# Moving a normalisation step and edge sums in VectorE's order, and a small addition from GpSimd to ScalarE

### What is the reference?

```python
# layer 0, per batch f
df = -(_grad(A0*f, rows) + _grad(A1*f, cols)) \
     + 0.5*(_grad2(B0*f, rows) + _grad2(B1*f, cols) + 2 mixed terms of B2*f)
x = maximum(f + df * dt[b], 0)
# layer 1
hidden = gelu(x @ down_W.T + down_b)
hidden = hidden @ expert_W[id[b]].T + expert_b[id[b]] + domain_emb[id[b]]
x = hidden @ up_W.T + up_b + x
mu, var = mean(x, -1), mean(square(x - mu), -1)
out = (x - mu) * rsqrt(var + 1e-5) * ln_gamma + ln_beta
```

### Which lines change?

The step `finish` of VectorE moves from ahead of the Ym product to between the u_ps product and the V product that reads its result. The edge sums move from ahead of `finish` to between the Ym product and the u_ps product that overwrites what Ym reads. The addition of D*eps to the sums of squares (128 x 2 elements), which GpSimd did ahead of the power, becomes an activation on ScalarE, placed one operation of the Relu kind behind the sums of squares.

```diff
@@ GpSimd
             def inverse_deviation(q, n):
 
-                pool.wait_ge(s["squares_done"], q * 2 + 2)
-                pool.tensor_tensor(out=var_eps[:, n, :], in0=squares[:, n, :], in1=d_eps[:, :], op=ALU.add).then_inc(s["ve_done"], 1)
                 pool.wait_ge(s["ve_done"], q + 1)
                 pool.tensor_tensor(out=rstd[:, n, :], in0=var_eps[:, n, :], in1=minus_half[:, :], op=ALU.pow).then_inc(s["rstd_ready"], 1)
@@ ScalarE
+            def above_zero(q, n):
+
+                act.wait_ge(s["squares_done"], q * 2 + 2)
+                act.activation(var_eps[:, n, :], squares[:, n, :], ACT.Identity, bias=d_eps[:, 0:1]).then_inc(s["ve_done"], 1)
+
             def body(b, k):
                 last = isinstance(b, int) and b == NB - 1
                 if known(b, 2):
                     statistics((b - 2) * 2 + 1, (2 * k + 1) % 4)
+                    late = ((b - 2) * 2 + 1, (2 * k + 1) % 4)
+                else:
+                    late = None
...
                 for c in range(CB):
                     act.wait_ge(s["x_ready"], b * CB + (c + 1))
                     act.activation(xT[:, c, 1:S - 1], x_ps[(c + k) % 2][:, 1:S - 1], ACT.Relu).then_inc(s["x_taken"], 1)
+                    if c == 0 and late:
+                        above_zero(*late)
                     if c == 0:
...
                         if known(b):
                             statistics((b - 1) * 2, (2 * (k - 1)) % 4)
+                    if c == 2 and known(b):
+                        above_zero((b - 1) * 2, (2 * (k - 1)) % 4)
                 if last:
 
                     statistics((b - 1) * 2 + 1, (2 * k + 3) % 4)
+                    above_zero((b - 1) * 2 + 1, (2 * k + 3) % 4)
...
             for q in range(2 * NB - 2, 2 * NB):
                 statistics(q, q % 4)
+                above_zero(q, q % 4)
@@ VectorE, row_terms
                 edge_products(h, ends)
                 dve.tensor_tensor(out=U[:, h, :, :], in0=u_ps[:, :, :], in1=c_xp[:, :, J], op=ALU.mult).then_inc(s["xp_done"], 1)
+                dve.tensor_tensor(out=Ym[:, h, :, 1:H], in0=u_ps[:, :, 0:H - 1], in1=c_ym[:, :, H * h:H * h + H - 1], op=ALU.mult).then_inc(s["ym_done"], 1)
                 dve.wait_ge(s["de_ready"], n + 1)
                 edge_columns(h)
+
+                dve.wait_ge(s["ym_done"], n + 1)
+                dve.tensor_tensor(out=u_ps[:, :, :], in0=u_ps[:, :, :], in1=c_xm[:, :, J], op=ALU.mult).then_inc(s["xm_done"], 1)
                 q = pair_of(b, k, h, 5)
                 if q:
                     finish(*q)
-                dve.tensor_tensor(out=Ym[:, h, :, 1:H], in0=u_ps[:, :, 0:H - 1], in1=c_ym[:, :, H * h:H * h + H - 1], op=ALU.mult).then_inc(s["ym_done"], 1)
-                dve.wait_ge(s["ym_done"], n + 1)
-                dve.tensor_tensor(out=u_ps[:, :, :], in0=u_ps[:, :, :], in1=c_xm[:, :, J], op=ALU.mult).then_inc(s["xm_done"], 1)
                 dve.wait_ge(s["d_done"], n + 1)
                 dve.wait_ge(s["edge_done"], n + 1)
                 dve.wait_ge(s["xm_done"], n + 1)
```

### What does the profiler show before the change?

The page is one execution under the profiler, slowest core; times in us unless marked ns, Lnnn a source line. Parts: engine busy times, 40 slices in busy tenths (PEclk is TensorE's granted clock), DMA queues, the critical chain, the costliest instruction groups (busy, mean ns, idle before and its releaser), DMA issues. The chain is left out here.

```text
span 635.6 us, 12357 instructions
## 1 busy us (share of the span) xinstructions
PE 592.8 (93%) x3667; PEld 440.2 (69%) x3667; DVE 595.4 (94%) x775; ACT 544.9 (86%) x1024; POOL 562.5 (89%) x493
## 2 busy tenths in 40 slices
PE   1897899999999999999999999999999999999994
PEld 0455777777777777777777777777777777777672
DVE  6998899999999999999999999999999999999965
ACT  0766989999999999999999999999999999999873
POOL 2288999999999999999999999999999999999951
PEclk9899999999999999999999999999999999999998
DMA  9968567766666677766666677666666777666452
GB/s 255 355 260 226 129 166 216 216 159 200 188 167 175 191 210 215 190 177 194 183 159 191 194 215 215 168 194 187 173 166 196 204 215 202 167 196 188 75 181 100
DMA packets 33911, 121.66 MB, mean 191 GB/s; under 512 B 3667, under 2 KB 5770, under 8 KB 29158
## 3 DMA queue, kind: packets, MB, share of 16 engines
q1 hardware_dynamic: 24208, 87.80, 36.9%
q0 software_dynamic: 9264, 33.05, 30.3%
q10 hardware_dynamic: 422, 0.60, 0.4%
HBM read 50.10 MB, written 38.31 MB: 139 GB/s over the span
## 5 line engine op out<-in xcount | busy, mean ns | idle before, releaser
L367 POOL TENSOR_TENSOR C<-f,W 128x1024 f32<-128x1024 f32 x63 | 159.1, 2525 | 4.1
L665 PE MATMUL x_ps<-wide,YmDYp 128*128 128x128 f32 x1008 | 143.0, 274 | 14.4 <-POOL YmDYp L374 11.2
L374 POOL TENSOR_TENSOR YmDYp<-u,c_yp 128x1020 f32<-128x1020 f32 (+1 forms) x63 | 149.5, 2374 | 0.0
L665 PEld LDWEIGHTS x_ps<-wide,YmDYp 128*128 128x128 f32 x1008 | 115.8, 140 | 38.0 <-POOL YmDYp L374 18.3
L697 PE MATMUL y_ps<-comb,hT 128*128 128x512 f32 x256 | 131.0, 593 | 0.8 <-ACT hT L551 0.8
L707 PE MATMUL x_ps<-xT,downT 128*128 128x512 f32 x256 | 115.2, 593 | 0.7 <-ACT xT L524 0.7
L699 PEld LDWEIGHTS y_ps<-wide,xbT 128*128 128x128 f32 x512 | 64.0, 140 | 67.4 <-issue 67.4
L438 ACT ACTIVATE u_ps<-f,dt_u 128x1024 f32<-128x1024 f32 x64 | 72.5, 1133 | 41.1 <-DVE V L938 38.4
L962 DVE SCALAR_TENSOR_TENSOR y_ps<-y_ps,neg_mean,gamma 128x512 f32<-128x512 f32 x128 | 90.2, 751 | 4.1 <-ACT spent L508 4.1
L978 DVE SCALAR_TENSOR_TENSOR g<-y_ps,rstd,beta 128x512 f32<-128x512 f32 x128 | 89.6, 742 | 2.1 <-POOL rstd L381 1.8
L508 ACT ACTIVATE spent<-y_ps,neg_mean 128x512 f32<-128x512 f32 x128 | 88.0, 709 | 0.0
(11 more groups left out here) (143 smaller groups left out, 1028.5 us busy)
## 6 DMA issues: line engine op xcount, KB each, us to landing
f<-in_x_dram SPq DMA_DIRECT2D x32, 1024.0 KB, 4.8
out_dram<-g SPq DMA_DIRECT2D x64, 512.0 KB, 3.1
U<-YmDYp POOLq DMA_DIRECT2D x63, 512.0 KB, 5.0
comb<-comb_dram SPq DMA_DIRECT2D x32, 258.0 KB, 4.8
comb_dram<-staged SPq DMA_DIRECT2D x1, 1032.0 KB, 4.5
c_c<-in_L_cond_B_grid_dram SPq DMA_DIRECT2D x1, 1024.0 KB, 4.9
c_xm<-in_L_cond_A_grid_dram SPq DMA_DIRECT2D x1, 1024.0 KB, 10.1
g<-in_L_cond_B_grid_dram SPq DMA_DIRECT2D x1, 1024.0 KB, 15.3
```

The source lines that it names most:

```text
L367: pool.tensor_tensor(out=C[:, h, :, :], in0=f[:, k, :, J], in1=W[:, :, :], op=ALU.mult).then_inc(s["c_done"], 1)
L374: pool.tensor_tensor(out=Yp[:, h, :, 0:n], in0=u[:, k, :, lo:lo + n], in1=c_yp[:, :, lo:lo + n], op=ALU.mult).then_inc(s["y_done"], 1)
L665: return pe.matmul(bank[:, t_out * P:t_out * P + P], term, place, start=start, stop=stop, is_transpose=True, skip_group_check=True)
```

### How long did it take before?

| | |
|---|---|
| median of 3 runs | 637.5 us (637.01 to 637.98) |
| the profiled execution, its span | 637.39 us, 635.6 us |
| granted TensorE clock, mean | 0.994 |
| busy: PE, DVE, ACT, POOL | 592.8, 595.4, 544.9, 562.5 us |
| busy share at 300 to 400 us: PE, DVE, ACT, POOL | 97.8, 97.0, 92.4, 95.7% |

### What happened to the run time?

The kernel now needs 5.3% more time.

The kernel after takes 671.07 us (670.86 to 671.48, 4 runs) beside 637.56 us for the one before: ratio 1.0527, 95% interval 1.0509 to 1.0545, slower by 33.5 us. The range given was 653 to 669 us, so the direction was as forecast and the size was not. The profiled execution took 670.86 us, with a span of 669.0 us and a mean granted TensorE clock of 0.992 (0.994 before).

What follows compares the result with a forecast made beforehand. The prediction took one closed loop per batch through finish, up, down, Gelu and ScalarE as the bound: 0.99 us more on 17.96 us, about 27 batches, +26.5 us less perhaps 1 us, giving 663 us, range 653 to 669 us.

Steps and rivals of the forecast that it cites:

- Step 1: GpSimd loses an addition and VectorE fills gaps of about 0.1 us before u_ps, 0.2 us before V; each alone shortens the pass.
- Step 2: On TensorE, up's 1.45 us slack after finish becomes a wait of about 0.88 us, as finish ends near 327.45, not 325.17.
- Step 3: The 0.88 us delay returns every batch: up, down, Gelu, ScalarE's work to u_ps and VectorE's pass with finish form one loop.
- Step 4: Per batch 0.88 us wait plus 0.11 us activation, 0.99 us on 17.96; about 27 batches give +26.5 us, less perhaps 1 us.
- The other side: up doesn't depend on finish so or has more slack; most of TensorE's idle 14.4 us returns, about 624 us; faster 0.07.

### Why the prediction had the direction and the cause right and the size too small

**The main cause.** VectorE's `finish` reads two PSUM banks for the last time; the change put it behind the Ym and u_ps products. In the first half of a batch it now ends 6.15 instead of 3.86 us after the start of the half's first product, Z: 2.3 us later. TensorE's `up` for the second pair of the batch before needs those banks, and had started 1.45 us after `finish` ended. It now waits 1.5 us for it in 29 of the 32 batches, 43.8 us in all. What follows `up` leads back to `finish` within one batch (`down`, Gelu, statistics, Relu, scaling of u_ps, Z), so the delay comes again every round: 19.16 us instead of 17.97, 28 times, which is 33.4 of the 33.5 us. With VectorE's new order alone, without the moved addition, the kernel took 670.28 us, and with the moved addition alone 632.65 us. With the whole change, but `finish` just one operation earlier, ahead of the u_ps product, it took 637.3 us; with VectorE's first half in the old order whole, 632.4 us; with `finish` put back in the second half alone, 670.9 us.

**Step 1, what the change gives: right for the addition, not borne out for the gaps.** The prediction said that GpSimd's saved addition and VectorE's filled gaps each shorten the pass when taken alone. VectorE's pass from Z to the end of V, before (first two lines) and after:

```profile
321.31 1.23 DVE L920 TENSOR_TENSOR Z<-u_ps,c_z 128x1024 f32<-128x1024 f32 x1
...
327.70 1.23 DVE L938 TENSOR_TENSOR V<-u_ps,YmDYp 128x1024 f32<-128x1024 f32 x1
...
337.38 1.23 DVE L932 TENSOR_TENSOR Z<-u_ps,c_z 128x1024 f32<-128x1024 f32 x1 [1.50 <-ACT u_ps L436]
...
343.45 1.21 DVE L951 TENSOR_TENSOR V<-u_ps,YmDYp 128x1024 f32<-128x1024 f32 x1
```

It fell from 7.62 to 7.28 us, but VectorE waits the more for it: 48.8 us before Z instead of 7.8. The addition moved alone made the kernel 5.3 us faster (632.65 us); with the gaps filled in the second half as well it took 632.4 us, so they gave the kernel nothing there.

**Step 2, the slack of `up` becomes a wait: right, but the wait is longer than said.** `finish` was forecast to end where the u_ps product had ended, less 0.1 us, that is 6.14 us after Z; it ends after 6.15 us, and `up` starts 0.06 us later. That is 0.90 us later after Z than before (6.21 against 5.31), close to the 0.88 us that were added to each batch. The wait itself was called 0.88 us too and is 1.49: TensorE is ready for `up` 4.72 us after Z instead of 5.31. Of these 0.59 us, 0.36 are the wait for Yp that it no longer has; the rest wasn't traced. The longer wait adds nothing to the round, whose length goes by the path through `finish`.

**Step 3, the delay isn't absorbed: right.** The prediction said that it comes again in each batch, because `up`, `down`, the Gelu, ScalarE's work up to the scaling of u_ps and VectorE's pass form one loop. All these stand in the chain that ended last, and their times add up to the measured round, 19.15 us.

**Step 4, the terms of the sum: this step failed.** The prediction added 0.88 + 0.11 = 0.99 us to a batch, for 27 batches, and took 1 us off at the end; a round grew by 1.19 us, 1.02 from VectorE's order and 0.17 from the activation. Four terms were mis-sized, each a little and all to the same side:
- `up` itself: 2.6 us were taken from a pass without a wait. Behind a wait it takes 2.69 us; its first two matmuls show 1.12 instead of 1.02 us. Over 28 rounds 0.09 us are 2.5 us.
- The added activation was priced 0.11 us, like the copy of the edge rows, and takes 0.18 us to the next start (335.43 to 335.61); the stretch from Gelu to u_ps grew by 0.17 us, from 5.25 to 5.42. That is 1.7 us more than forecast, and with VectorE's part alone a round was indeed 0.17 us shorter, 18.99 us.
- The rounds: 27 were counted, the trace shows 28 that are longer by 1.19 us. 1.2 us.
- The end: 1 us was deducted for GpSimd's missing addition; the last rounds and the end show no net gain, so nothing was to be deducted.

With the remaining 0.05 us a round of small change (1.4 us) these terms make 7.8 us, and 25.5 forecast plus 7.8 is 33.3 of 33.5 us.

**The range** ended at 669 us, 6 us above the forecast of 663. A loop multiplies an error of 0.2 us a round by 28, which is 5.6 us and uses up that margin alone; the missing round and the 1 us taken off at the end, 2.2 us together, put the result outside.

**The other side** was that `up` doesn't depend on `finish` in this way and that most of TensorE's idle 14.4 us come back, for about 624 us. It would have needed `finish` off the loop. With it off, the gain was far smaller: 5.3 us with the moved addition alone, and 5.4 us with the first half in the old order.

### What carries over to other kernels?

Before moving an operation to fill a gap, list who waits for its semaphore and how long after it they start. A move beyond that slack can be paid once a round if the waiter's work leads back to the operation, however many gaps the move fills. The slack itself can shrink with the change: here `finish` one operation earlier than in the changed kernel ended only 1.13 us later than before, inside the old slack of 1.45 us, and `up` still waited 0.34 us. In a loop like this one, operations that free a buffer belong early, and a gap is better filled with one that nobody waits for. Size the result as loop length times rounds: count the rounds in the trace, take durations behind a wait where there will be a wait, and widen the range by the error of one term times the rounds.

### What did the runs show of the hardware?

A run of matmuls that started behind a wait took longer than the same run in a full stream: 2.69 against 2.60 us for `up`, at a granted clock of 1.00 in both stretches. Two operations of VectorE of which the second waits for the first by a semaphore are called tied here. The tie cost 0.22 us between the u_ps product and V (1.36 us from start to start before, 1.14 us to an untied successor after), and an operation of 128 x 8 results between Ym and the u_ps product is hidden: 1.24 us from start to start with it and without it. A 128 x 2 activation of ScalarE, 0.32 us long in the profile, held the next one back by 0.18 us, the 128 x 8 copy, 0.24 us long, by 0.11 us; no run here tests why they differ.
